# Block turns on VectorE and four batches of queries in one projection, in a cross-attention and top-2 expert kernel

### What does this kernel compute?

```python
# x (32,100,128), ctx (32,1444,128), all float32; 16 heads of 8
x = x + xattn(layernorm(x), ctx, ctx, mask)       # q, k, v, o projections 128x128
#   scores = clip(q k^T / sqrt(8), -50, 50); attn = exp / sum exp; out = attn v; out @ W_o.T, masked by rows
x = x + ffn(layernorm(x))                         # 8 experts, hidden 512, gelu, the best two by gate
#   comb = softmax(x gate_w), top 2, renormalised; sum over the two of comb * gelu(x w1[e]) w2[e]
```

### What was edited?

VectorE's `transpose` turns each 32x32 block by itself. So the context is loaded such that a turn in blocks gives the right layout: partition 32g+i holds, of row 45i+t, the 32 columns of group g (`load_blocks`, from ScalarE's queue, 128 B a piece), and the last four rows go in by four small DMAs (`load_over`). `turn_keys` turns a third of the context on VectorE. `take_sums` turns `o_sum` as it takes it, the heads are weighed in that layout, and one more block turn makes `attnT`. The queries of four batches are projected in one matmul, all of them by the end of batch 0, into `q_all`. The normalisation of the tokens goes from VectorE to GpSimd. `x` is loaded in three parts, and the set-up before the loop has another order: the first keys are split ahead of the second part of `x`, only one round of queries is made before the loop, and the first scores no longer wait for the mask.

```diff
-    HALF_AT = [6] * 6 + [11] * 5 + [14] * 4 + [18] * 5 + [21] * 4
+    HALF_AT = [5] * 3 + [8] * 3 + [9] * 2 + [11] * 2 + [15] * 6 + [21] * 4 + [23] * 4
...
-    STEPS = [("turn", 0), ("turn", 1), ("heads", 0), ("value", 0), ("queries", 0), ("key", 0), ("project", 0),
-             ("value", 1), ("key", 1), ("query", 0), ("turn", 2), ("tokens", 0), ("gate", 0), ("value", 2),
-             ("key", 2), ("rank", 0)]
-    STEP_AT = [0, 0, 3, 4, 5, 6, 8, 8, 10, 10, 13, 13, 15, 16, 17, 19]
+    STEPS = [("key", 0), ("project", 0), ("value", 0), ("key", 1), ("key", 2), ("tokens", 0), ("gate", 0),
+             ("value", 1), ("value", 2), ("rank", 0)]
+    STEP_AT = [7, 9, 12, 14, 14, 15, 16, 17, 19, 19]
...
-    ALONE = PREPARE[7:9] + [("first query", n) for n in range(2)] + PREPARE[9:]
+    TURN_AT = [0, 7, 11]
+    WEIGHED = 5
+    SPLIT_AT = 15
+    ALONE = [("value", 0), ("query", 0), ("value", 1), ("value", 2)]
+    NORM_AT = [1, 3, 5, 8, 10, 13, 16]
+    FIRST_PLAN = sorted([(c, s) for s, c in zip(STEPS, STEP_AT) if s in PREPARE]
+                        + [(c, ("norm", r + 1)) for r, c in enumerate(NORM_AT)]
+                        + [(c + 1, ("query", r + 1)) for r, c in enumerate(NORM_AT)])
+    X_PARTS = [slice(0, QB), slice(QB, 4 * QB), slice(4 * QB, B)]
...
-            def load_ctx(b, p):
-                sp.dma_start(ctx_nat[p][:, 0:FULL, :],
-                             ctx[b, 0:FULL * P, :].rearrange("(p t) d -> p t d", t=FULL)
-                             ).then_inc(ctx_loaded[p], 16)
...
+            def load_over(b, p):
+                for i in range(OVER):
+                    sp.dma_start(ctx_cols[p][i:P:Q, WHOLE * Q:BLOCKS * Q], ctx[b, WHOLE * Q + i, :].rearrange("(g d) -> g d", d=Q)
+                                 ).then_inc(ctx_over_loaded[p], 16)
...
+            def load_blocks(b, p):
+                act.dma_start(ctx_cols[p][:, 0:WHOLE * Q].rearrange("p (t d) -> p t d", d=Q),
+                              ctx[b, 0:WHOLE * Q, :].rearrange("(i t) (g d) -> g i t d", t=WHOLE, d=Q)
+                              ).then_inc(ctx_loaded[p], 16)
...
-            def attend(b):
+            def attend(b, p):
+                if not (isinstance(b, int) and b + 2 >= B):
+                    act.wait_ge(ctxT_ready, KSTEPS * (b + 1))
+                    load_blocks(b + 2, p)
...
-            def project_q(scratch, b):
-                cols = slice(b * SQ, (b + 1) * SQ) if isinstance(b, int) else bass.ds(b * SQ, SQ)
-                last = nc.tensor.matmul(scratch[:, 0:SQ], w_turned[:, WQ, :], xT[:, cols], start=True, stop=True)
-                return last
+            def project_q(into):
+                return nc.tensor.matmul(into[:, 0:NQ], w_turned[:, WQ, :], xT, start=True, stop=True)
...
-                elif name == "heads":
-                    pe.wait_ge(o_taken, f + 1)
-                    for n in range(4):
-                        last = nc.tensor.transpose(into[0:SQ, n * P:(n + 1) * P],
-                                                   o_raw[:, n * SQ:(n + 1) * SQ], ident[:])
-                elif name == "queries":
-                    last = nc.tensor.transpose(into[:, 0:SQ], attn[:], ident[0:SQ, 0:SQ])
...
+            def turn_keys(i, p, b, k):
+                if k == 0:
+                    dve.wait_ge(ctx_loaded[1 - p], 16 * (i + 1 + p))
+                    dve.wait_ge(ctx_over_loaded[1 - p], 16 * (OVER * (i + 1) + p))
+                dve.wait_ge(scratch_filled, (value_turned(b - 1, k) if later(b) else ALONE.index(("value", k))) + 1)
+                cols = slice(KEY_BLOCKS[k].start * Q, KEY_BLOCKS[k].stop * Q)
+                nc.vector.transpose(ctxT[:, cols], ctx_cols[1 - p][:, cols]).then_inc(ctxT_ready, 1)
...
-                nc.vector.tensor_copy(o_raw[:], o_sum[:, 0:GQ]).then_inc(o_taken, 1)
+                nc.vector.transpose(o_turned[:].rearrange("p s n w -> p (s n w)"), o_sum[:]).then_inc(o_taken, 1)
+
+            def weigh_heads(f):
+                dve.wait_ge(o_taken, f + 1)
+                nc.vector.reciprocal(rden[:], o_turned[:, :, :, 2 * DH]).then_inc(rden_ready, 1)
...
+                nc.vector.transpose(attnT[:], attn[:].rearrange("p n w -> p (n w)")).then_inc(attnT_ready, 1)
...
-            def norm_tokens(f):
-                for k in range(TOP):
-                    ins = nc.vector.tensor_scalar(rows[:, k, TOKEN:D], tokens_of(f), moments1[:, 0:1],
-                                                  rstd1[:, 1:2], ALU.subtract, ALU.mult)
...
+                for k in range(TOP):
+                    ins = nc.gpsimd.tensor_scalar(rows[:, k, TOKEN:D], token[:], moments1[:, 0:1],
+                                                  rstd1[:, 1:2], ALU.subtract, ALU.mult)
...
             moments_of(0)
-            moments_of(1)
-            for k in range(KSTEPS):
-                first_keys(k)
-            for r in range(2):
-                first_norm(r)
-            for r in range(2, QSTEPS):
-                moments_of(r)
...
+            first_keys(0)
+            first_norm(0)
+            first_keys(1)
+            first_keys(2)
+            split_queries(0)
+            moments_of(1)
+            moments_of(2)
+            first_norm(1)
+            moments_of(3)
+            split_queries(1)
+            first_norm(2)
+            first_norm(3)
```

More of the change, by code:

```diff
@@ L83, in xattn_moe @@
     QSTEPS = B // QB
+    Q = 32
+    WHOLE = SK // Q
+    OVER = SK - WHOLE * Q
+    BLOCKS = WHOLE + 1
+    KEY_BLOCKS = [slice(k * KC * P // Q, min((k + 1) * KC * P // Q, BLOCKS)) for k in range(KSTEPS)]
     DVE_NORMS = 4
@@ L97, in xattn_moe @@
     assert max(UNITS[0::2]) <= SB0 and max(UNITS[1::2]) <= SB1
-    assert TILES == 12 and B % 2 == 0 and D == P
-    PREPARE = [("query", 0)]
-    for k in range(KSTEPS):
-        PREPARE += [("turn", k), ("key", k)]
-    PREPARE += [("value", k) for k in range(KSTEPS)]
-    FINISH = [("heads", 0), ("queries", 0), ("project", 0), ("tokens", 0), ("gate", 0), ("rank", 0)]
-    STEPS = [("turn", 0), ("turn", 1), ("heads", 0), ("value", 0), ("queries", 0), ("key", 0), ("project", 0),
-             ("value", 1), ("key", 1), ("query", 0), ("turn", 2), ("tokens", 0), ("gate", 0), ("value", 2),
-             ("key", 2), ("rank", 0)]
@@ L114, in xattn_moe @@
-    STEP_AT = [0, 0, 3, 4, 5, 6, 8, 8, 10, 10, 13, 13, 15, 16, 17, 19]
+    assert TILES == 12 and B % 2 == 0 and D == P and 2 * DH * HG // 2 == Q and VW <= Q and SQ <= 4 * Q and OVER > 0
+    PREPARE = [(name, k) for k in range(KSTEPS) for name in ("key", "value")]
+    FINISH = [("project", 0), ("tokens", 0), ("gate", 0), ("rank", 0)]
+    STEPS = [("key", 0), ("project", 0), ("value", 0), ("key", 1), ("key", 2), ("tokens", 0), ("gate", 0),
+             ("value", 1), ("value", 2), ("rank", 0)]
@@ new lines, in xattn_moe @@
+    SPLIT_AT = 15
[4 more added lines that the diff above has]
+                        + [(c + 1, ("query", r + 1)) for r, c in enumerate(NORM_AT)])
+    FIRST_STEPS = [s for _, s in FIRST_PLAN]
+    FIRST_AT = [c for c, _ in FIRST_PLAN]
+    X_PARTS = [slice(0, QB), slice(QB, 4 * QB), slice(4 * QB, B)]
@@ L123, in scratch_step, with is_first @@
+    MOMENTS_AT = {3: 4, 4: 5, 5: 6, 6: 7}
+    BEFORE = len(ALONE) + len(FIRST_STEPS) - len(STEPS)
+    assert len(STEPS) == len(STEP_AT) and len(STEPS) % 2 == 0 and BEFORE >= 0 and len(NORM_AT) == QSTEPS - 1
+    def is_first(b):
+        return isinstance(b, int) and b == 0
     def scratch_step(b, n):
-        return len(STEPS) * b + len(ALONE) + n
+        return len(ALONE) + n if is_first(b) else len(STEPS) * b + BEFORE + n
     def scratch_use(b, n):
-        use = len(ALONE) + n
+        if is_first(b):
+            return (len(ALONE) + n) % 2, (len(ALONE) + n) // 2
+        use = BEFORE + n
@@ L130, in scratch_use @@
         return use % 2, len(STEPS) // 2 * b + use // 2
     def planned(b, c):
-        first = isinstance(b, int) and b == 0
+        if is_first(b):
+            return [(FIRST_STEPS[n], n) for n in range(len(FIRST_STEPS)) if FIRST_AT[n] == c]
         last = isinstance(b, int) and b == B - 1
         steps = [n for n in range(len(STEPS)) if STEP_AT[n] == c and (not last or IN_LAST[n])]
-        return [((FIRST_STEPS if first else STEPS)[n], sum(IN_LAST[:n]) if last else n) for n in steps]
-    NEEDS = {("queries", 0): ("heads", 0), ("project", 0): ("queries", 0), ("gate", 0): ("tokens", 0)}
@@ L140, in xattn_moe, with value_turned @@
-    NEEDS.update({("key", k): ("turn", k) for k in range(KSTEPS)})
+        return [(STEPS[n], sum(IN_LAST[:n]) if last else n) for n in steps]
     def needed_use(step, b):
-        if step not in NEEDS:
+        if is_first(b) and step[0] == "query":
+            return scratch_use(b, FIRST_STEPS.index(("norm", step[1])))
+        if step[0] != "gate":
             return None
-        n = STEPS.index(NEEDS[step])
+        n = STEPS.index(("tokens", 0))
         return scratch_use(b, sum(IN_LAST[:n]) if isinstance(b, int) and b == B - 1 else n)
+    def value_turned(b, k):
```

(146 more changed lines are left out.)

137 lines of the change are left out of this document (67 added, 70 removed).

### What does the profiler show before the change?

The page is one execution under the profiler, slowest core; times in us unless marked ns, Lnnn a source line. Parts: engine busy times, 40 slices in busy tenths (PEclk is TensorE's granted clock), DMA queues, the critical chain, the costliest instruction groups (busy, mean ns, idle before and its releaser), DMA issues.

```text
span 1088.7 us, 32326 instructions
## 1 busy us (share of the span) xinstructions
PE 1007.0 (92%) x10544; PEld 767.3 (70%) x10545; DVE 765.7 (70%) x2084; ACT 755.7 (69%) x1088; POOL 222.7 (20%) x324
## 2 busy tenths in 40 slices
PE   3599999999999999999999999999999998499980
PEld 2477777777777777777777777777777775399980
DVE  3567777777777777777777777777777776344433
ACT  1477787777777777787777777777777786144430
POOL 2711111111111111111111111111111111155554
PEclk8699999999999999999999999999999999599995
DMA  6535555555555555555555555555555546122216
GB/s 172 160 128 179 176 180 177 175 177 177 177 175 178 175 177 175 177 175 176 176 176 176 176 175 173 174 174 174 173 173 174 173 150 189 28 70 64 66 43 181
DMA packets 144308, 172.71 MB, mean 159 GB/s; under 512 B 32224, under 2 KB 88548, under 8 KB 144276
## 3 DMA queue, kind: packets, MB, share of 16 engines
q1 hardware_dynamic: 139380, 165.67, 46.4%
q0 software_dynamic: 4896, 6.63, 2.1%
HBM read 36.83 MB, written 22.08 MB: 54 GB/s over the span
## 4 chain that ended last, share of the span: by engine, by line
PE 89%; DMA 3%; SPq 3%; POOL 2%; issue 1%; DVE 1%; ACT 1%; POOLq 0%; DVEq 0%; ACTq 0%
PE scores L735 31%; PE o_sum L747 26%; PE scratch L672 7%; PE scratch L661 7%; PE scores L854 5%; PE scores L865 5%; PE scratch L656 4%; DMA x_all<-in_x_dram 1%; PE scratch L708 1%; SPq L528 1%; POOL w_sb L590 1%; ACT probs L949 1%; PE scratch L717 1%; SPq L447 1%; PE scratch L713 1%
## 5 line engine op out<-in xcount | busy, mean ns | idle before, releaser
L949 ACT ACTIVATE probs<-scores 128x800 f32<-128x800 f32 (+1 forms) x640 | 596.7, 977 | 144.5 <-PE scores L735 143.7
L1094 DVE TENSOR_SCALAR probs<-probs 128x800 f32<-128x800 f32 (+1 forms) x640 | 401.3, 660 | 57.9 <-ACT probs L949 54.4
L735 PE MATMUL scores<-q_stack,k_stack 128*128 128x400 f32 x1536 | 423.3, 385 | 16.8 <-DVE mask_f L1081 11.3
L735 PEld LDWEIGHTS scores<-q_stack,k_stack 128*128 128x128 f32 x1536 | 250.0, 190 | 99.1 <-issue 49.5
L747 PE MATMUL o_sum<-probs,v_both 128*17 128x200 f32 x6144 | 291.3, 334 | 0.6 <-DVE probs L1094 0.6
L747 PEld LDWEIGHTS o_sum<-probs,v_both 128*17 128x17 f32 x6144 | 164.7, 97 | 120.4 <-DVE probs L1094 36.3
L615 POOL DMA_INDIRECT expert_rows<-rows,row_atu x64 | 75.0, 1172 | 483.0 <-DVE row_atu L1191 443.2
L672 PE MATMUL scratch<-w_turned,ctxT 128*128 128x128 f32 x768 | 102.2, 277 | 0.0
L672 PEld LDWEIGHTS scratch<-w_turned,ctxT 128*128 128x128 f32 x768 | 98.3, 193 | 0.3 <-ACT q_full L917 0.2
L661 PE MATMUL scratch<-ctxT,w_turned 128*128 128x512 f32 x186 | 90.7, 569 | 0.0
L913 ACT COPY k_full<-scratch 128x512 f32<-128x512 f32 (+1 forms) x93 | 52.1, 561 | 26.2 <-PE scratch L661 24.0
(11 more groups left out here) (145 smaller groups left out, 751.1 us busy)
## 6 DMA issues: line engine op xcount, KB each, us to landing
k_stack<-k_hi SPq DMA_DIRECT2D x192, 256.0 KB, 2.9
k_stack<-k_lo SPq DMA_DIRECT2D x192, 256.0 KB, 3.0
expert_rows<-fill SPq DMA_DIRECT2D x32, 406.2 KB
xT_and_ctx<-in_ctx_dram SPq DMA_DIRECT2D x16, 704.0 KB
ctx_nat<-in_ctx_dram SPq DMA_DIRECT2D x16, 704.0 KB
q_rep<-q_parts SPq DMA_DIRECT2D x128, 50.0 KB
q_stack<-q_rep SPq DMA_DIRECT2D x128, 50.0 KB, 1.9
v_both<-expert_rows SPq DMA_DIRECT2D x57, 65.0 KB, 1.8
```

The source lines that it names most:

```text
L735: last = nc.tensor.matmul(score_banks(c)[:, m, :], k_stack[p][:, g, t * P:(t + 1) * P], q_stack[p][:, :, g, :], start=True, stop=True)
L949: nc.scalar.activation(probs_of(c), score_banks(c), ACT.Exp, scale=SCALE).then_inc(exp_ready, 1)
L1094: nc.vector.tensor_scalar(chunk, chunk, LOW, HIGH, ALU.max, ALU.min).then_inc(probs_ready, 1)
```

### What were the times without the change?

| what | before |
|---|---|
| median of the timed executions | 1088.33 us |
| the profiled execution: own time, span | 1090.64 us, 1088.7 us |
| busy in 100:500 us: TensorE, VectorE, ScalarE, GpSimd | 400.00, 313.50, 317.80, 56.96 us |
| busy in 20:40 us: TensorE, VectorE | 4.69, 14.78 us |
| busy share of the DMA engines in 100:500 us | 0.53 |
| granted TensorE clock in 100:500 us | 1.00 |
| longest single wait of TensorE | 11.3 us, first scores (L735) on `mask_f` (L1081) |

### What was expected?

TensorE, never idle in the steady batches, was taken to bound the kernel where the change acts. From 1088 us, 51 us came off for the batches and 17 us for the start: 1020 us, range 1004 to 1054.

### Did it help?

The kernel now needs 4.0% less time.

| what | after |
|---|---|
| median of the timed executions | 1045.26 us (before, beside it: 1088.4 us) |
| ratio of the times, with its 95% interval | 0.9595 [0.9547, 0.9644] |
| the same kernel timed once more | 1041.66 us (before 1088.19 us), ratio 0.9578 [0.9557, 0.9599] |
| forecast | 1020 us, 1004 to 1054 |

The kernel became faster by 43 to 47 us, less than the 68 us that the likeliest case had. Its span is 1038.4 us.

What follows compares the result with a forecast made beforehand.

Steps and rivals of the forecast that it cites:

- the likeliest case: Whole kernel: 51 us gained in the batches and 17 us in the start, giving 1020 us from 1088 us.
- the forecast 51 us: Steady batches: each falls from 27.46 to 25.8 us, new waits included, a gain of 51 us over 31 batches.
- TensorE's floor: Steady batches: without context turns, head-sum turns and single-batch query projections, TensorE needs 25.4 us, about 2.0 us less.
- VectorE at 23.2 us a batch: Steady batches: VectorE takes over the turns, sheds two normalisations, and rises from 21.5 to 23.2 us a batch.
- 0.4 us of new waits: Steady batches: VectorE, busy 91% of the new period, adds 0.4 us of waits, making a batch 25.8 us.
- The start gains 17 us: Start: earlier key split and no mask wait, net of eight token and query rounds in batch 0, gain 17 us.
- A piece of 128 B costs 27 ns: Context load: 5760 packets at an estimated 27 ns take 9.7 us a batch; all transfers fit in 22 us.
- the strongest way to a slower kernel: Context load: at 52 ns a packet, DMA sets a 31 us batch, about 1180 us; chance of slower 0.12.

### Why was the forecast right in direction and 22 to 25 us too low?

The kernel got faster because TensorE, which is busy all but 1 us in 400 of the batches, lost its turns of the context and of the head sums: a batch fell from 27.46 to 25.71 us, 54.3 us over 31 batches. With only these turns put back on TensorE and all else of the change left in, the batch was 27.46 us again and the kernel took 1093.46 us against 1041.66 us. The forecast of 1020 us is 21.7 us below this. The start is what it had wrong: it counted on 17 us there, and the start lost 6.6 us. About half of this miss of 23.6 us, 11.3 us, is the price of the context's arriving in 5760 pieces of 128 B a batch: with the same bytes in 128 whole pieces (in another layout, so only its time counts) the kernel took 1023.7 us, 18.0 us less, of which 11.3 us lay in the start. Another 6 us is batch 0, which took that much longer than before. The last 6 us or so are open. Of the whole miss, 6 us were hidden because the batches gave 3.3 us more than the forecast 51 us and what follows attention gave 2.7 us that were not forecast. That 1023.7 us comes so near to 1020 us is luck: there the batches give 31 x 1.95 = 60.5 us, not 51 us, and the start 3.9 us, not 17 us.

- *TensorE's floor, 2.0 us a batch less, 25.4 us.* Right to 0.1 us: with whole pieces the batch is 25.51 us. The small pieces add 0.20 us to that.
- *VectorE at 23.2 us a batch and 91% of it, with 0.4 us of new waits.* The load was right, 22.9 us and 89%. The new waits of TensorE did not come: it is busy 398.96 of 400 us. An engine 89% busy cost the batch nothing, and the ring of chunks between the two engines is the likely reason, though no run took it away. 51 us was forecast for the batches and 54.3 us came.
- *The start gains 17 us.* This step failed: the start lost 6.6 us. The forecast took off the waits it saw before (the large load of `x` ahead of the first keys, the mask ahead of the first scores, which waited 11.3 us for it). It did not ask what the new transfers would collide with, and it gave no price to the rounds of tokens and queries that batch 0 took over. The first keys were indeed split earlier, at 15.3 us instead of 21.0 us. But the first scores started at 42.0 us, against 42.1 us before: they now waited 19.8 us for the queries. The context load of 5760 pieces, issued at 1.5 us on ScalarE's queue, held the next DMA of that queue for 13.57 us and ran beside all others, and the third part of `x` left at 40.53 us. With whole pieces the first scores started at 30.9 us, and 11.3 us of the start came back (whether by the free queue or by the freer transfers was not told apart). Another queue for the queries' DMAs alone gave nothing that the spread shows (1043.33 us). Batch 0 is the second part. From its first scores to those of batch 1 it took 30.5 us before, 36.4 us after and 36.3 us with whole pieces, so the pieces do not explain it. With the last normalisations on VectorE as well it took 34.3 us. What holds the rest, about 4 us, was not tried. Even with both mended the start gained only 5.9 us on the kernel before (858.51 us, the end of the value sums, less 31 x 25.51 us is 67.7 us, against 73.6 us), not 17.
- *A piece of 128 B costs 27 ns, so the new load fits.* It costs 13.1 ns of a DMA engine (27 ns is what pieces of 512 B took at the median in the trace of before), and the strongest way to a slower kernel, 52 ns a piece, is far off. But engine time was the wrong measure. The pieces come at 375 a microsecond in a stretch where little else runs, at which 5760 would take 15 us and keep the engines 31% busy. Beside the stacking of the keys they come more slowly: of one load, issued at 283.99 us, the five stretches of 5 us from 284 us on move 705, 1697, 1870, 1086 and 406 pieces, so it takes about 25 us. VectorE's first turn wants it at 313.69 us, 29.7 us after the issue. In the trace of the changed kernel none was late. In one execution of a variant, of 1050.24 us, two were not: one took 33.9 us, and VectorE waited 8.2 us for the two.

The Trainium skill, in "DMA: Bandwidth & Descriptors", section "Why small descriptors are slow (HBM only)", says that each packet carries a fixed overhead. The trace agrees in that small pieces move fewer bytes in an engine's time: 13.1 ns for 128 B is 9.8 B/ns, while the 5632 B pieces of the old load took 215 ns at the median, 26 B/ns. The Trainium skill, in "Perfetto Trace Analysis", section "What "DMA-bound" means", has a second bound beside the engines, descriptor generation, seen as solid DMA slices on the issuing sequencer. The slice of 13.57 us on ScalarE's queue, with the DMA engines 64% busy in 20:40 us, fits that, and it is gone (0.65 us) with 128 pieces. No run separates it from other causes.

### What carries over to other kernels?

When an engine is full, work taken off it is worth its time on that engine, and a neighbour at nine tenths could take it here without a wait. Before a load is cut into small pieces, reckon how long the pieces take to arrive, not only the share of the DMA engines; compare that with the time until the data are wanted, and look at what stands behind the load in the same queue. A start that has several large transfers in flight is not forecast by taking off the waits that were there before, and work moved out of the start into the first batch needs a price there.

### What did the runs show of the hardware?

- DMA pieces of 128 B from DRAM took 13.1 ns each on an engine and came at 375 a microsecond in the stretch read, which kept sixteen engines 31% busy. One load of 5760 of them took about 25 us from its issue, in a steady batch.
- VectorE's block turn of float32 took 313 ns for 128x128 and 705 ns for 128x512 from SBUF. The Trainium skill has 311 ns for 128x128 bf16 ("VectorE: DVE Perf Modes", section "The three transpose paths"); the trace agrees, with 313 ns for float32.
- GpSimd's instructions took longer in the changed kernel, where VectorE is fuller: the same addition on 100x1 values took 241 ns before (L605) and 1011 ns after (L648), and a normalisation of 100x128 there took 1107 ns where VectorE had taken 335 ns. What causes it was not tried. It stayed off the path in the steady batches; in batch 0 and at the end of attention GpSimd is on it.

The two pages' rows: line 605 of before and line 648 of after are the same instruction.

```profile
L605 POOL TENSOR_SCALAR rstd<-moments 100x1 f32<-100x1 f32 x32 | 7.7, 241 | 212.8 <-DVE moments L1134 212.8
```

```profile
L648 POOL TENSOR_SCALAR rstd<-moments 100x1 f32<-100x1 f32 x32 | 32.4, 1011 | 125.1 <-DVE moments L1205 125.0
L654 POOL TENSOR_SCALAR rows<-token,moments,rstd 100x128 f32<-100x128 f32 x64 | 70.7, 1107 | 6.9 <-POOL rstd L650 6.9
```
